# Three stages of a vision tower in one block: shared FFN transposed and partly inside the last attention tile, attention prologue reordered

### Which function is being tuned?

```python
h = tok(x, W, gamma)                                   # patch product, layer norm, gain
h = h + attn(layernorm(h), q_c, beta, Wq, ..., bo)     # 16 heads of 16, 64 learnt queries, running sums over 8 rows
xf = layernorm(h)
w = scatter(softmax(top_k(xf @ Wg, 2)))                # 8 experts, 2 chosen per token
y  = einsum(silu(xf @ W1[e]) * (xf @ W2[e]), W3[e], w) # routed: hidden 352
hs = silu(xf @ Ws1) * (xf @ Ws2)                       # shared: hidden 704
h = h + y + hs @ Ws3
h = h + cosine_attention(layernorm(h))                 # per image, 256 x 256
h = h + tanh(layernorm(h) @ weight @ aux1 @ aux2 + bias)
```

### What does the change do?

- The three blocks of attention, shared and routed stage become one; per engine, their instruction streams follow each other directly. Attention's buffers and the routed weights share one arena of SBUF, so the routed weights are loaded once the attention's last logits are copied.
- The shared FFN works on groups of 4 tiles (512 tokens). Gate and up hold weights stationary and write hidden x tokens, so no transposes are needed: per group five pieces of 128 hidden rows by 512 tokens, and one of the last 64 rows, where two halves of 256 tokens go to the two halves of the output partitions. Down takes six products per tile, the last with 64 rows of weights.
- Pieces 0 to 3 and the gate of piece 4 are issued inside the drain of the last attention tile.
- The row scatter goes before the tag scatter. The first two routed tiles are loaded and the first is transposed before the last shared down product.
- Attention's first two tiles are issued in another order, and the first token product no longer waits for gamma. In the final stage image 0 is summed on VectorE, its loads alone are issued ahead of the block's end, the second product of the fused weights moves in, and the power operation has 4 elements a partition in place of 6.

```diff
+    def products(n, out, first):
+        g, j = chunk(n)
+        for c in range(KD):
+            cols = slice(first + j * P, min(first + (j + 1) * P, first + HS))
+            if j < FULL:
+                last = nc.tensor.matmul(out, ws12[:, c, cols], x2T_all[:, GT * g:GT * (g + 1), c, :],
+                                        start=c == 0, stop=c == KD - 1)
+            else:
+                for a in range(2):
+                    t = GT * g + a * GT // 2
+                    last = nc.tensor.matmul(out[REST * a:REST * (a + 1), :], ws12[:, c, cols],
+                                            x2T_all[:, t:t + GT // 2, c, :], start=c == 0, stop=c == KD - 1)
+        return last
...
+    def down(pe, g, half):
+        if g == 0 and half == 0:
+            pe.wait_ge(att["h2_ok"], NT)
+            pe.wait_ge(att["lg_ok"], NT)
+        ge(pe, u["h_ok"], (g + 1) * (FULL + 1))
+        ge(pe, u["y_ok"], GT * g + half)
+        pY = pYs[half]
+        for a, i in enumerate((half, half + GT // 2)):
+            for j in range(FULL):
+                nc.tensor.matmul(pY[a], hT[:, (g * (FULL + 1) + j) % RING, i * P:(i + 1) * P], ws3[:, j, :],
+                                 start=j == 0, stop=False)
+        for a in range(2):
+            rows = slice(REST * a, REST * (a + 1))
+            last = nc.tensor.matmul(pY[a], hT[rows, (g * (FULL + 1) + FULL) % RING, half * P:(half + 1) * P],
+                                    ws3[rows, FULL, :], start=False, stop=True)
+        last.then_inc(u["y_mm"], 1)
...
+    def tensor(pe):
+        up(pe, LEAD)
+        for n in range(LEAD + 1, UN):
+            g, j = chunk(n)
+            gate(pe, n)
+            up(pe, n)
+            if n == LEAD + 1:
+                count_slots(pe)
+            if g > 0 and j < 2:
+                down(pe, g - 1, j)
...
 # attention, TensorE order
+            if k == NT:
+                sh.gate(pe, 2)
...
+            if k == NT:
+                sh.up(pe, 2)
+            if k == NT + 1:
+                sh.gate(pe, 4)
...
+            if k == NT - 1:
+                sh.gate(pe, 0)
+                sh.up(pe, 0)
...
+            if k == NT - 1:
+                sh.gate(pe, 1)
+            if k == NT:
+                sh.gate(pe, 3)
+                sh.up(pe, 3)
...
+            if k == NT - 1:
+                sh.up(pe, 1)
...
 # shared stage, GpSimd
+        pool.wait_ge(slots_ok, 1)
+        pool.wait_ge(keep["xs_zero"], 16)
+        for t in range(NT):
             for n in range(2):
+                nc.gpsimd.indirect_dma_start(
+                    out=keep["xs"], out_offset=bass.IndirectOffsetOnAxis(ap=slots[:, t, n:n + 1], axis=0),
+                    in_=x2_all[:, t, :], in_offset=None).then_inc(keep["sent"], 16)
+        pool.wait_ge(prob_ok, 1)
+        pool.wait_ge(keep["tag_fill"], 16)
...
 # routed stage, TensorE and VectorE
+    def tensor(pe, sh):
+        sh.down(pe, G - 1, 0)
+        pe.wait_ge(keep["w_in"], 32)
...
+        step(-2, 0, -1)
+        sh.down(pe, G - 1, 1)
+        run(pe, step, -1)
...
+    def vector(dve):
+        vector_h(nc, dve, u, 0, 0)
+        dve.wait_ge(keep["tags_in"], 16)
+        nc.vector.tensor_copy(row_of[:], tags[:, :, 1]).then_inc(ids_ok, 1)
...
 # final stage
+            def first_sums():
+                dve.wait_ge(h_in[0], 48)
+                v.tensor_tensor(ysum[:], yin[:, 0, 0], yin[:, 0, 1], ALU.add).then_inc(s["ys_ok"], 1)
+                dve.wait_ge(s["ys_ok"], 1)
+                v.tensor_tensor(hs[:, 0], hin[:, 0], ysum[:], ALU.add).then_inc(s["hs_ok"], 1)
```

More of the change, by code:

```diff
@@ L1 @@
+import math
 import numpy as np
@@ L3 @@
 from concourse import mybir
+from collections import namedtuple
 from contextlib import ExitStack
@@ L33 @@
 HK = [P, P, HE - 2 * P]
+HS = 2 * HE
+FULL = HS // P
+REST = HS - FULL * P
+G = 4
+GT = NT // G
+GN = GT * P
+HALF = GN // 2
+UN = G * (FULL + 1)
+LEAD = 4
+ARENA = 22000
+RING = 8
 TOP = 2
@@ L56, in has, with __init__, __call__ @@
     return not isinstance(k, int) or lo <= k < hi
+SimpleStage = namedtuple("SimpleStage", "sync tensor scalar gpsimd vector")
+SharedStage = namedtuple("SharedStage", "weights store gate up down tensor silu scalar product vector gpsimd")
+class Carver:
+    def __init__(self, arena, at=0):
+        self.arena, self.at = arena, at
+    def __call__(self, name, shape):
+        size = math.prod(shape[1:])
+        part = self.arena[:, self.at:self.at + size]
+        self.at += size
+        assert self.at <= ARENA, name
+        axes = [f"a{n}" for n in range(len(shape) - 1)]
+        if len(axes) == 1:
+            return part
+        return part.rearrange(f"p ({' '.join(axes)}) -> p {' '.join(axes)}", **dict(zip(axes, shape[1:])))
@@ new lines, in tensor_gate, with tensor_up @@
+def tensor_gate(nc, pe, u, n, par, w):
+    ge(pe, u["xT_ok"], n + 1)
+    ge(pe, u["sil_ok"], n - 1)
+    for c in range(KD):
+        last = nc.tensor.matmul(u["gate"][par], u["xT"][:, par, c, :], w(c)[0], start=c == 0, stop=c == KD - 1)
+    last.then_inc(u["gate_mm"], 1)
+def tensor_up(nc, pe, u, n, par, w):
+    ge(pe, u["h_ok"], n - 1)
+    for c in range(KD):
+        last = nc.tensor.matmul(u["up"][par], u["xT"][:, par, c, :], w(c)[1], start=c == 0, stop=c == KD - 1)
+    last.then_inc(u["up_mm"], 1)
@@ new lines, in tensor_transpose_h, with tensor_down @@
+def tensor_transpose_h(nc, pe, u, n, par, ident):
+    ge(pe, u["h_ok"], n + 1)
+    ge(pe, u["hT_ok"], n)
+    for c in range(KH):
+        last = nc.tensor.transpose(u["pHT"][0:HK[c], c * P:(c + 1) * P], u["h"][:, par, c * P:c * P + HK[c]], ident[:])
+    last.then_inc(u["h_tr"], 1)
+def tensor_down(nc, pe, u, n, par, w3):
+    ge(pe, u["hT_ok"], n + 1)
+    ge(pe, u["y_ok"], n - 1)
+    for c in range(KH):
+        last = nc.tensor.matmul(u["y"][par], u["hT"][0:HK[c], c, :], w3(c), start=c == 0, stop=c == KH - 1)
+    last.then_inc(u["y_mm"], 1)
@@ L215, in scores @@
[L215 to L240, removed]
@@ L256, in values @@
[L256 to L295, removed]
@@ L599, in _, with o_transpose @@
-        @block.vector
-        def _(dve):
-            v = nc.vector
-            dve.wait_ge(e_in, 16)
-            dve.wait_ge(c_ok, 3)
+            else:
+                ge(pe, s["cwT_mm"], 2 * t + 1)
+            for j in (2 * part, 2 * part + 1, 2 * part + 4, 2 * part + 5):
+                rows = rows_of(j)
+                last = mm(Y[:, at(j):at(j) + P], qc[rows, j, :], kT[rows, j // 4, :], start=True, stop=True)
+            last.then_inc(s["cwT_mm"], 1)
+        def o_transpose(t):
+            ge(pe, s["on_ok"], t + 1)
+            ge(pe, s["ln_ok"], min(t + 2, NT))
+            if t == NT - 1:
+                ge(pe, s["wT_ok"], NT)
+            for c in range(KD):
+                last = tr(pOT[:, c * P:(c + 1) * P], on[:, :, :].rearrange("p h d -> p (h d)")[:, c * P:(c + 1) * P],
+                          ident[:])
+            last.then_inc(s["o_tr"], 1)
@@ new lines, in router, with tok @@
+        def router(t):
+            ge(pe, s["x2T_ok"], t + 1)
+            ge(pe, s["h0_ok"], min(t + 5, NT))
+            for c in range(KD):
+                last = mm(pLg, x2T_all[:, t, c, :], wg[:, c, :], start=c == 0, stop=c == KD - 1)
+            last.then_inc(s["lg_mm"], 1)
+        def tok(t):
+            ge(pe, s["x2T_ok"], t - 3)
+            if t == 1:
+                ge(pe, s["h0_ok"], 1)
+            if t == 2:
+                ge(pe, s["h0_ok"], 2)
+            if t == 3:
+                ge(pe, s["h0_ok"], 3)
+            if t == 0:
+                pe.wait_ge(tok_in, 16)
+            ge(pe, x_in[t % 2], (t // 2 + 1) * 16)
+            for c in range(KF):
+                last = mm(pTok, xt[0:FK[c], t % 2, c, :], wtok[0:FK[c], c, :], start=c == 0, stop=c == KF - 1)
+            last.then_inc(s["tok_mm"], 1)
@@ new lines, in out_project, with w_transpose @@
+        def out_project(t):
+            ge(pe, s["oT_ok"], t + 1)
+            ge(pe, s["cwd_ok"], min(t + 3, NT))
+            if t == NT - 2:
+                ge(pe, s["sc_ok"], NT)
+            if t == NT - 1:
+                ge(pe, s["h2_ok"], NT - 1)
+            for c in range(KD):
+                last = mm(pY, oT[:, c, :], wo[:, c, :], start=c == 0, stop=c == KD - 1)
+            last.then_inc(s["y_mm"], 1)
+        def w_transpose(t):
+            ge(pe, s["w_ok"], t + 1)
+            ge(pe, s["qkm_ok"], min(t + 2, NT))
+            if t == NT - 1:
+                ge(pe, s["ln_ok"], NT)
+                ge(pe, s["oT_ok"], NT - 1)
+            for j in range(HP):
+                last = tr(X[:, j * P:(j + 1) * P], w[:, j, :], ident[:])
+            last.then_inc(s["w_tr"], 1)
@@ new lines, in cw_transpose, with weights_of_values @@
+        def cw_transpose(t):
+            ge(pe, s["cwT_ok"], t + 1)
+            ge(pe, s["h2_ok"], t - 1)
+            ge(pe, s["cwd_ok"], t + 1)
+            for j in range(HP):
+                last = tr(Y[:, j * P:(j + 1) * P], cwT[:, t % 2, j % 2, j // 2, :], ident[:])
```

(285 more changed lines are left out.)

1384 lines of the change are left out of this document (574 added, 810 removed).

### What does the profiler show before the change?

One profiled execution on the slowest core, in us unless ns is written; L12 is line 12 of the kernel. 1 busy time (PEld: TensorE's weight loads), 2 busy tenths in 40 slices (PEclk: granted clock), 3 DMA queues, 4 the chain that ended last, 5 costly groups with the idle time before them and its releaser, 6 DMA issues. The chain is left out here.

```text
span 710.4 us, 17390 instructions
## 1 busy us (share of the span) xinstructions
PE 648.2 (91%) x6429; PEld 490.0 (69%) x6430; DVE 349.9 (49%) x729; ACT 294.3 (41%) x701; POOL 222.6 (31%) x268
## 2 busy tenths in 40 slices
PE   2989899999999999669999999699999999937997
PEld 1657677777777777556777777477777777726885
DVE  2257688888788888536222222122222222218964
ACT  1235555655665665324323232133232232204774
POOL 0023123222222223200777750022222222248931
PEclk9999999999999999959999999899999999987999
DMA  5202800000000000009302430111212111354012
GB/s 173 74 20 73 288 24 23 14 14 13 14 14 13 14 2 3 2 25 405 142 16 60 127 103 15 41 58 59 66 59 66 60 59 66 103 177 135 6 41 75
DMA packets 32446, 48.74 MB, mean 69 GB/s; under 512 B 5328, under 2 KB 28432, under 8 KB 32000
## 3 DMA queue, kind: packets, MB, share of 16 engines
q1 hardware_dynamic: 27136, 37.63, 16.0%
q0 software_dynamic: 4528, 9.39, 4.0%
q10 hardware_dynamic: 720, 0.86, 0.4%
HBM read 29.21 MB, written 18.68 MB: 67 GB/s over the span
## 5 line engine op out<-in xcount | busy, mean ns | idle before, releaser
L1119 POOL DMA_INDIRECT ys<-yo,row_of x39 | 37.4, 958 | 166.9 <-DVE yo L1193 165.3
L571 POOL TENSOR_TENSOR w<-ex,rn 128x1024 f32<-128x1024 f32 x16 | 37.7, 2356 | 109.7 <-ACT ex L500 109.7
L819 DVE TENSOR_TENSOR ro_h<-ro_sil,ps 128x352 f32<-128x352 f32 x39 | 20.3, 521 | 93.3 <-PE ps L779 93.3
L565 POOL TENSOR_TENSOR r<-ve,mhalf 128x1 f32<-128x1 f32 x48 | 26.3, 547 | 121.5 <-DVE ve L625 121.5
L796 PE MATMUL ps<-w_all,ro_hT 128*128 (+1 forms) x234 | 57.2, 380 | 0.7 <-ACT ro_hT L810 0.7
L771 PE MATMUL ps<-w_all,ro_xT 128*128 x156 | 54.6, 473 | 1.1 <-ACT ro_xT L1176 1.1
L779 PE MATMUL ps<-w_all,ro_xT 128*128 x156 | 53.1, 463 | 0.0
L803 ACT ACTIVATE ro_sil<-ps 128x352 f32<-128x352 f32 x39 | 18.1, 463 | 82.9 <-PE ps L771 82.9
L803 ACT ACTIVATE sh_sil<-ps 128x352 f32<-128x352 f32 x32 | 14.8, 463 | 85.5 <-PE ps L771 85.5
L819 DVE TENSOR_TENSOR sh_h<-sh_sil,ps 128x352 f32<-128x352 f32 x32 | 16.7, 521 | 63.6 <-PE ps L779 63.5
L796 PE MATMUL ps<-ws_all,sh_hT 128*128 128x256 f32 (+1 forms) x192 | 46.8, 380 | 0.6 <-ACT sh_hT L810 0.6
(11 more groups left out here) (195 smaller groups left out, 1413.8 us busy)
## 6 DMA issues: line engine op xcount, KB each, us to landing
w_all<-in_w SPq DMA_DIRECT2D x1, 5632.0 KB, 16.9
xs<-zeros_all SPq DMA_DIRECT2D x1, 4992.0 KB, 18.2
xr<-xs SPq DMA_DIRECT2D x39, 128.0 KB, 2.0
yin<-ys SPq DMA_DIRECT2D x16, 256.0 KB, 3.2
xt<-in_x SPq DMA_DIRECT2D x16, 192.0 KB, 2.3
w_all<-in_w SPq DMA_DIRECT2D x1, 3072.0 KB, 23.8
hb<-h_all SPq DMA_DIRECT2D x16, 128.0 KB, 2.6
hin<-hb SPq DMA_DIRECT2D x8, 256.0 KB, 4.0
```

The lines of the kernel that those rows point to most:

```text
L565: nc.gpsimd.tensor_tensor(r[:], ve[:], mhalf[:], ALU.pow).then_inc(s[f"r{n}_ok"], 1)
L571: nc.gpsimd.tensor_tensor(w[:, :, :].rearrange("p j c -> p (j c)"), ex[:], rn[:], ALU.mult)\
L819: nc.vector.tensor_tensor(u["h"][:, par, :], u["sil"][:, par, :], u["up"][par], ALU.mult).then_inc(u["h_ok"], 1)
L1119: nc.gpsimd.indirect_dma_start(out=keep["ys"], out_offset=bass.IndirectOffsetOnAxis(ap=row_of[:, k:k + 1], axis=0), in_=yo[:, k % 2, :], i ...
```

### What were the times without the change?

| | |
|---|---|
| time, median of 3 (lowest to highest) | 704.28 us (704.06 to 705.43) |
| the profiled execution: its time, its span | 712.23 us, 710.4 us |
| TensorE matmuls busy | 648.2 us (91%), 6429 instructions |
| VectorE, ScalarE, GpSimd busy | 349.9, 294.3, 222.6 us |
| mean granted TensorE clock | 0.963 of full |
| attention: last logits copied | 318.12 us |
| shared FFN: first gate matmul, last sum starts | 319.05 us, 450.63 us |
| routed stage: first gate matmul, last down product starts | 455.84 us, 622.91 us |
| final stage: first sum on GpSimd, its first matmul | 632.60 us, 641.67 us |

### What was expected?

TensorE's instruction stream was taken to bound attention, shared and routed stages, and latency the drains between. Gains of 28 (attention's end to shared end), 7 (hand-over), 4 (end) and 2 us (prologue) sum to 41 on 704.3: about 663 us, range 653 to 676.

### Did it help?

Change in run time: -4.7%.

The changed kernel takes 673.43 us (median of 4, 672.65 to 674.55) against 704.86 us for the kernel before in the same comparison: ratio 0.953, interval 0.9478 to 0.9582. That is 31.4 us less; 41 were forecast, and the time lies inside the range of 653 to 676.

A forecast was written before the change was run, and what follows sets the result against it.

The forecast's parts named there:

- The drain: Attention's last tile: pieces 0 to 3 and a gate, 15.6 us, move into it; it lengthens by 3 us.
- The transposed form: Shared stage: transposes dropped (10 us), paired 64-wide pieces overlap; 128 us become 114 us.
- stalls for the routing: Shared stage: the routing was expected to cost 2 us of stalls.
- The hand-over: Shared to routed stage: hardly more than one gate and up are done before the second gate; gain 7 us.
- The feared late tags: Tag scatter: tags arrive near 101 us, just when the routed stage wants them; a few us may come back.
- The end: Final stage: image 0's sums on VectorE, fewer loads ahead of it and the smaller power gain 4 us.
- The prologue: Start of attention: gain 2 us.
- The rival that would have made the kernel slower: Shared pieces stretch the drain, pieces do not overlap (10 us), tags late: 707 us; chance of slower 0.03.

### Why was the prediction right in direction and range, and 10 us too low?

**The main cause, as measured.** The kernel became 31.4 us faster (704.86 to 673.43 us), and the largest single part is work moved into an idle drain. Nine of the shared stage's product groups (four whole pieces and a gate) now run while the last attention tile drains through GpSimd, VectorE and ScalarE. With these put back behind the attention the kernel took 688.53 us, 15.1 us more. The new prologue order gave 3.3 us, also by its own run. The other parts are differences of trace lengths: the hand-over from the shared to the routed stage 7.3 us, the transposed form of the shared FFN 7.1 us, and the way from the last routed product to the end -1.8 us. The sum is 31.0 us. That it comes so near is in part luck: the old hand-over took 10.3, 11.6 and 13.1 us in three traces of the old stages, so its gain is 7.3 to 10.2 us, and that of the form 6.1 to 7.1.

**The drain: right, and better than forecast.** The prediction priced the moved work at 15.6 us and took off 3 us because the drain would lengthen. It lengthened by 1.3 us: from the last product in front of the first piece to the last logits 24.4 us passed with the pieces and 23.1 without. What kept this small is a wait and a rate. In the kernel before TensorE waits 4.82 us for GpSimd ahead of eight transposes, which then take 1.97 us, at half rate; filled, the wait is 1.40 us and the same eight take 1.10 us. The pieces delay the chain of the last tile and keep the granted clock at full, which gives most of the delay back.

**The transposed form: the step that was mis-sized.** The prediction counted columns: 128 us of old units to 114 us, plus 2 us of stalls for the routing. With no piece in the drain the stretch from the last logits to the last shared sum took 126.4 us, against 133.5 us in the old form (with only the prologue changed): 7.1 us where that count gave 12. With the pieces in the drain it took 110.9 us where about 101 were forecast. Two things make up 8.4 of these 9.9 us; the rest was not traced.
- The streams were priced too low. A full piece takes 3.54 us, the last one 1.88, and one half of the down product 4.41 + 0.63 us. Over 20, 4 and 8 of them that is 70.8 + 7.5 + 40.3 = 118.6 us, 4.6 more than the 114. The two 64-row products of the down step overlap only in part (0.63 us where 0.88 is serial).
- TensorE waits four times, 3.8 us in all, for VectorE's sums of the first half, because the second half reuses one PSUM bank. With a bank for each sum these waits went and the kernel took 668.74 us, 4.7 us less. The diff shows it: the down product waits on a count that rises with the half. Routing adds one wait of 1.9 us, the 2 that were forecast. The Trainium skill states in "PSUM — Partial Sum Buffer", in the section on bank collisions, that two engines may not be in one bank and partition quadrant at once; the kernel's semaphores keep to that, and no run here shows a collision.

**The hand-over: right.** Forecast 7 us, measured 7.3 (up to 10.2 against the other traces of the old stages): from the last shared sum to the second routed gate 10.3 us became 3.0. Barrier, load and transpose of the first tile and the slow first gate (2.71 us for four instructions, now 1.45) are all gone. The feared late tags did no harm: their load into SBUF was issued at 403.2 us and landed 6.5 us later, and their first use is at 419.6 us.

**The end: the step that failed.** The prediction gave 4 us for image 0's sums on VectorE, fewer loads ahead and a smaller power; none of the three was run alone. From the last routed product to the end it became 1.8 us longer: the first transpose came 2.1 us earlier (16.7 us behind that product, against 18.8), and from there to the end 68.8 us became 72.7. Fewer loads did not let the block end earlier, because GpSimd's drain (the instruction DRAIN, its last in the block) ends it: 3.23 us before, where it hid behind the issue of eight loads, 5.95 us now. The merged block takes away the drains that stood between the stages, so the last one stands behind 103 indirect transfers and a plain one. With one more drain in GpSimd's idle time the last took 3.24 us, the first transpose came 2.7 us earlier and the kernel took 671.51 us. Then image 0 alone was advanced. Image 1's loads are issued only after the block's end, at 593 us; its transposes are no earlier than before (24.5 us behind the last routed product, against 24.1). Waiting for it, TensorE lost 4.4 us and the granted clock fell to half from 605 to 615 us. Five idle products in that wait kept the clock up and gave 1.3 us, though the four times overlap those without them: from image 1's transposes to the end 63.4 us had become 64.9, and with the idle products it was 63.5. So the clock cost some 1.4 us, and the rest of the loss is that image 1 did not come earlier. VectorE and GpSimd, busy 8.4 to 9 of 10 us there at half clock and at full, most likely bound these images.

**The prologue: right in size, by another way than the traces suggest.** Forecast 2 us, measured 3.3 us (702.24 against 705.54, with nothing else changed). The two traces differ there by 11 us, from 42.1 to 31.0 us at the first transpose of tile 1, and would have misled. The traced executions of the kernel before took 712.2 and 714.5 us, against a median of 704 to 705, and both have that transpose at 42.1 to 42.2 us. Where the executions near 704 us save their 8 us stays open; the stretch ahead of the last logits is where the traces are most out of proportion with the times.

So the balance of the 41 us forecast against 31 found is: drain and form together 20.4 us (21.7 less the 1.3 by which the drain lengthened) instead of 28, the end -1.8 instead of +4, the hand-over and prologue 0.3 and 1.3 us better. That leaves 29 us, and 2 of the 31.4 lie within the scatter of the old kernel's traces. The rival that would have made the kernel slower needed a stretched drain, pieces that do not overlap and late tags; the drain stretched by 1.3 us, and the other two did not come.

### What carries over to other kernels?

When stages are joined, fill the drain of one with pieces of the next that depend on nothing in it: here 15.6 us of products lengthened the drain by only 1.3. When products are re-formed, price the new stream by start-to-start times and then go through its PSUM banks: a bank used twice within a step showed as four waits of up to 1.2 us, 3.8 in all, and 4.7 us of time. And look at what the barriers that you take out did on the quiet: an engine's drain instruction may move, grow, and end the block.

Before subtracting traces, compare each traced execution's own time with the median; take lengths of stages, not positions. Two kernels here copied their last logits at the same moment of their traces (306.01 and 306.04 us), and yet the drain of one was 1.3 us longer.

### What did the runs show of the hardware beyond what was expected?

- GpSimd's drain instruction was longer the more indirect DMAs had been issued since the last one, though all had been waited for: 3.23 us after 39, 5.37 us after 64, 5.95 us after all 103 of them. The number is not all: with a plain load just issued it took 9.21 us after 64.
- The granted clock in a latency-bound drain is a matter of filling: half from 285.9 to 309.8 us without the pieces, full with them, and the attention's own products of this stretch then took 1.0 to 1.2 us in place of 2.0 to 2.1.
- Products of 64 columns in pairs on the two halves of the array (16 instructions) took 1.88 us where a serial count gives 3.5; a pair of 64-row products (4 instructions) 0.63 where it gives 0.88.
